# Grouped-query attention of a four-part layer: the next group's first key tile is split over two batches, and one low-part subtraction changes places with a rotation

**Profiler page.** How to read it: one execution, slowest core, us unless ns; L and a number is a source line. 1 busy time by engine, 2 the same in 40 slices (tenths; PEclk the granted TensorE clock), 3 DMA queues, 4 the chain that set the end, 5 groups by cost and what they waited for, 6 DMA issues and landing times.

```text
span 1072.7 us, 14283 instructions
## 1 busy us (share of the span) xinstructions
PE 962.3 (90%) x4851; PEld 739.6 (69%) x4851; DVE 622.4 (58%) x1078; ACT 337.5 (31%) x599; POOL 411.1 (38%) x404
## 2 busy tenths in 40 slices
PE   4899999999998999999999988969999998848891
PEld 4677778877777877778777666727677675346671
DVE  5775664465753565752756655655456554958435
ACT  4322142142241142242231321125555457322220
POOL 4551532431531421620623334355443332617541
PEclk9899999999998999999999998989999997559996
DMA  8020110020100110200200203060000002223347
GB/s 289 11 79 1 48 61 10 4 76 29 50 30 12 40 40 30 79 1 11 75 5 1 70 1 98 1 244 11 11 20 10 0 0 96 79 108 117 129 137 264
DMA packets 37591, 63.77 MB, mean 59 GB/s; under 512 B 5600, under 2 KB 13216, under 8 KB 37408
## 3 DMA queue, kind: packets, MB, share of 16 engines
q1 hardware_dynamic: 32416, 50.70, 13.9%
q0 software_dynamic: 3680, 12.06, 3.4%
q10 hardware_dynamic: 1440, 0.24, 0.1%
HBM read 52.77 MB, written 10.22 MB: 59 GB/s over the span
## 4 chain that ended last, share of the span: by engine, by line
PE 78%; DVE 7%; issue 6%; POOL 5%; DMA 2%; ACT 2%; SPq 0%; ACTq 0%; DVEq 0%; POOLq 0%
PE ps L1303 16%; PE ps L1304 15%; PE ps L1305 15%; PE ps L1515 5%; PE ps L1392 5%; PE ps L1534 5%; PE ps L1400 4%; PE ps L1522 3%; PE ps L1408 2%; PE ps L1502 2%; POOL y_rows L589 2%; POOL rows_in L580 1%; PE ps L1584 1%; DVE at_lo L981 1%; PE ps L1313 1%
## 5 line engine op out<-in xcount | busy, mean ns | idle before, releaser
L481 POOL TENSOR_TENSOR q_t<-rot_a,rot_b 128x512 f32<-128x512 f32 x64 | 82.5, 1288 | 148.5 <-DVE rot_b L906 148.5
L1303 PE MATMUL ps<-wo_hi,at_hi 128*128 128x512 f32 x256 | 108.8, 425 | 18.5 <-DVE at_lo L981 11.8
L904 DVE TENSOR_TENSOR rot_a<-ps,cos 128x512 f32<-128x512 f32 x80 | 55.3, 691 | 115.5 <-PE ps L1305 115.5
L548 POOL TENSOR_TENSOR k_blk<-k_raw,m_full 32x512 f32<-32x512 f32 x64 | 80.8, 1262 | 89.7 <-ACT k_raw L764 85.9
L1303 PE MATMUL ps<-xt_hi,wq_hi 128*128 128x512 f32 x256 | 108.3, 423 | 0.2 <-issue 0.2
L1305 PE MATMUL ps<-xt_hi,wq_lo 128*128 128x512 f32 x256 | 101.7, 397 | 0.0
L1304 PE MATMUL ps<-xt_lo,wq_hi 128*128 128x512 f32 x256 | 101.7, 397 | 0.0
L1305 PE MATMUL ps<-wo_hi,at_lo 128*128 128x512 f32 x256 | 100.3, 392 | 0.0
L1304 PE MATMUL ps<-wo_lo,at_hi 128*128 128x512 f32 x256 | 100.1, 391 | 0.0
L709 ACT ACTIVATE at_hi<-ps 128x512 fp32r<-128x512 f32 x64 | 38.2, 597 | 189.4 <-PE ps L1408 189.4
L986 DVE TENSOR_TENSOR X<-ps,X 128x512 f32<-128x512 f32 x64 | 44.3, 692 | 84.8 <-PE ps L1305 84.8
(11 more groups left out here) (220 smaller groups left out, 2221.1 us busy)
## 6 DMA issues: line engine op xcount, KB each, us to landing
wq_raw<-in_wq SPq DMA_DIRECT2D x8, 1024.0 KB, 5.5
wo_raw<-in_wo SPq DMA_DIRECT2D x8, 1024.0 KB, 5.3
w_raw<-in_we SPq DMA_DIRECT2D x8, 1024.0 KB, 9.4
y_in<-y_rows SPq DMA_DIRECT2D x16, 256.0 KB, 5.7
X<-in_x SPq DMA_DIRECT2D x4, 512.0 KB, 13.3
wk_raw<-in_wk SPq DMA_DIRECT2D x8, 256.0 KB, 3.0
q_t<-in_ctx_t SPq DMA_DIRECT2D x2, 1024.0 KB, 10.6
wv_raw<-in_wv SPq DMA_DIRECT2D x4, 512.0 KB, 4.6
```

What stands on the lines that cost most here:

```text
L481: nc.gpsimd.tensor_tensor(dst, rot_a[:, r % 2, :], rot_b[:, r % 2, :], ALU.add).then_inc(rope_ok, 1)
L548: last = nc.gpsimd.tensor_tensor(k_blk[part, j, grp, :, hd, :], heads(k_raw[part, grp, :]), heads(m_full[part, j, :]), ALU.mult)
L904: nc.vector.tensor_tensor(heads(rot_a[:, r % 2, :]), heads(bank), bcast(cos[:, :], 4), ALU.mult)
L1303: nc.tensor.matmul(dst, w_hi, x_hi, start=start and k == 0, stop=False)
```

**Starting point.**

| what | value |
|---|---|
| median of 3 runs | 1075.96 us |
| the profiled execution's own time | 1074.52 us |
| its span in the trace | 1072.7 us |
| mean granted TensorE clock | 0.948 |
| PE busy | 962.3 us, 90% |
| DVE busy | 622.4 us, 58% |
| ACT busy | 337.5 us, 31% |
| POOL busy | 411.1 us, 38% |
| share of PE in the chain that ended last | 78% |

**Computes.**

```python
def _L0_xattn_ref(query, key, value, mask, Wq, Wk, Wv, Wo):
    q = (query @ Wq).reshape(b, t, h, d)          # h = 32, d = 128
    k = (key @ Wk).reshape(b, t, kv_h, d)         # kv_h = 8
    v = (value @ Wv).reshape(b, t, kv_h, d)
    q = apply_rope(q)
    k = apply_rope(k)
    q = q.reshape(b, t, kv_h, g, d)
    logits = jnp.einsum('btkgd,bTkd->bkgtT', q, k).astype(jnp.float32)
    logits = logits * ATTN_MULT
    logits = MAX_ATTN_VAL * jnp.tanh(logits / MAX_ATTN_VAL)
    logits = jnp.where(m, logits, -1e+30)
    weights = jax.nn.softmax(logits, axis=-1)
    attn = jnp.einsum('bkgtT,bTkd->btkgd', weights, v)
    attn = attn.reshape(b, t, h * d)
    return attn @ Wo
...
x = x + tanh(g_xattn[0]) * _L0_xattn_ref(_layernorm(x), ctx, ctx, mask, Wq, Wk, Wv, Wo)
x = x + tanh(g_ffn[0])   * _L0_ffn_ref(...)
x = x + tanh(g_xattn[1]) * _L1_xattn_ref(...)
x = x + tanh(g_ffn[1])   * _L1_ffn_ref(...)
```

**Change tried.** On VectorE, `lo_of(0)` stands ahead of `rotate(g, 9)`, the last rotation of a group, and the next group's first rotation, `rotate(g + 1, 0)`, stands behind `lo_of(7)`. On TensorE, the 12 matmuls of the next group's first key tile stood together behind `output(6)`; now the first 6 stand ahead of `output(5)` (in batch 6's turn of the loop), the other 6 ahead of `output(6)` (in batch 7's).

```diff
                 rotate(g, 8)
                 scale(0)
                 mask(2)
+                lo_of(0)
                 rotate(g, 9)
-                lo_of(0)
                 for b in range(1, B):
                     scale(b)
                     if b + 2 < B:
                         mask(b + 2)
                     add(b - 1)
-                    if b == B - 1 and not last:
-                        rotate(g + 1, 0)
                     lo_of(b)
                 if not last:
+                    rotate(g + 1, 0)
                     rotate(g + 1, 1)
                 add(B - 1)
...
-            def key_tile(g, half):
+            def key_tile(g, half, first=0, end=KT):
 
-                if half == 0:
+                if half == 0 and first == 0:
                     pe.wait_ge(wkl_ok, CREDIT + g + 1)
                 cols = slice(half * HALF, (half + 1) * HALF)
-                product(ps[:, half, :], [(wk_hi[:, k, :], wk_lo[:, k, :], ct_hi[:, k, cols], ct_lo[:, k, cols])
-                                         for k in range(KT)]).then_inc(kp_mm, 1)
+                last = product(ps[:, half, :], [(wk_hi[:, k, :], wk_lo[:, k, :], ct_hi[:, k, cols], ct_lo[:, k, cols])
+                                                for k in range(first, end)], start=first == 0, stop=end == KT)
+                if end == KT:
+                    last.then_inc(kp_mm, 1)
...
-                def next_keys(half):
+                def next_keys(half, first=0, end=KT):
                     if not last:
-                        pe.wait_ge(rot_ok, CREDIT + 10 * g + 9 + half)
-                        key_tile(g + 1, half)
+                        if first == 0:
+                            pe.wait_ge(rot_ok, CREDIT + 10 * g + 9 + half)
+                        key_tile(g + 1, half, first, end)
...
                     weighted(b)
                     if b + 2 < B:
                         scores(b + 2)
+                    elif b == B - 2:
+                        next_keys(0, 0, KT // 2)
+                    else:
+                        next_keys(0, KT // 2, KT)
                     output(b - 1)
-                    if b == B - 1:
-                        next_keys(0)
                     turn(b)
                 next_keys(1)
                 output(B - 1)
```

**Predicted.** The prediction took TensorE to bound the attention, with only its short gaps to win: 8 us from the key halves and 7 us from the first subtraction, 15 us off 1075.96, giving 1061 us, range 1057 to 1067.

**After the run.** Run time went down by 1.8%.

The changed kernel takes 1057.71 us (median of 5 runs, 1057.09 to 1058.63), against 1075.96 us before. The ratio is 0.9822, with a 95% interval of 0.9804 to 0.9841; on 1075.96 us that is 1056.8 us. It is faster by 18 to 19 us, where 15 us were forecast.

A forecast was written before the change was run, and what follows sets the result against it.

The forecast's parts named there:

- TensorE is the limit: In a 70 us attention stage TensorE is busy 68.11 us; only its short waits for `at_lo` can be won.
- half a key tile each fills 14 gaps of 0.52 us: Before the output products at a group's end, 1.4 us of key matmuls cover each TensorE gap: 7.3 us, counted as 8.
- rounded up to 8 us: At the 14 gaps, weighted sums end a little before their modelled end, so 7.3 us is counted as 8 us.
- `at_lo` of batch 0 comes 1.1 us earlier: At a group's beginning, the output product starts 1.1 us earlier and `turn(1)` 0.88 us earlier; 8 groups give 7 us.
- The last rotary sum on GpSimd: At a group's beginning, it comes 2.1 us later, still ahead of scores(4).
- rotating the next key tile behind `lo_of(7)` costs nothing: At a group's end, TensorE has the second key tile and output(7) to do first, so the move costs nothing.
- the later stages follow unchanged: Behind the attention, the stages follow unchanged.
- The way named for a slower kernel: Denser stream draws clock 0.95 in seven other attention stages: 24.5 us lost against 15 won, 1085 us; slower had chance 0.03.

**Why the prediction was right in its mechanism and too small in its sum.**

The main cause of the measured outcome is that TensorE's holes in front of the output products of batches 5 and 6 are filled: 11.1 of the 16.7 us by which the span shrank. The order of VectorE's first subtraction, `at_lo` of batch 0, gives 6.7 us in seven groups. What else moved the span comes to +1.1 us: +1.7 in the last group, +2.4 behind the attention, -2.0 where the loop jumps back, -0.7 in the other crossings from one group to the next, -0.2 at the start, and -0.1 between. In time, the subtraction moved alone won 4.0 us and the rest of the change alone 14.4 us, against 18 to 19 us for both.

- That TensorE is the limit, and only its short gaps can be won: right. In a 70 us stage of the attention its busy time rose from 68.11 us to 70.00 us.
- That half a key tile each fills 14 gaps of 0.52 us in front of an output product, 7.3 us, rounded up to 8 us as the weighted sums end a little before their modelled end: this is the step that failed. The places and their number were right, and the term was sized too small. With the key halves and the next rotation's move, and the first subtraction as before, the 14 holes gave 11.1 us (0.79 us each), and the kernel took 1060.86 us. The idle time in brackets runs from a modelled end. The true hole is from where the next matmul can start, 0.81 us behind the start of the weighted sums, to where it did start, 1.57 us behind it: 0.76 us. The prediction named the effect and gave it 0.7 us in all instead of 3 to 4. With the whole key tile in one of the two holes only 5.5 us came, so it is the hole that counts and not the work moved.
- That `at_lo` of batch 0 comes 1.1 us earlier, `turn(1)` then waits for the scaling of batch 1, and 0.88 us stay in each of 8 groups: right in the mechanism, with 0.96 us per group measured over turn(0) to turn(2) in seven groups. The eighth did not get it, and the forecast had no such wait: ScalarE stood there 4.5 us for a DMA, in front of the scores, and the 1.0 us that TensorE won it idled away, 2.08 us instead of 1.04. Behind that the clock fell to its lower level and cost another 1.7 us. So the forecast 7 us came as 6.7 us, and the last group gave back 1.7 us. With the subtraction moved alone the kernel won 4.0 us in all. With the DMA wait one batch later the changed kernel took 1052.63 us, and its last group was 4.0 us shorter. The last rotary sum on GpSimd, forecast 2.1 us later, came 1.7 us later behind `at_hi`, and the turns that follow were not longer for it.
- That rotating the next key tile behind `lo_of(7)` costs nothing: right, but it does more. With the halves and without that move the kernel took 1068.82 us against 1060.86: once the key tile no longer stands between output(6) and turn(7), nothing covers the 2.1 us of rotation in front of `at_lo`, and TensorE waits 0.6 us in each of 7 groups. The 2.0 us won where the loop jumps back go with this move as well (1.9 to 2.5 us in the four kernels that have it, none of the other four won more than 0.5 us), and no term of the forecast stood for them.
- That the later stages follow unchanged: missed by 2.4 us in the traces. From the last turn to the end it is 432.5 us before and 434.8 us after, with the same matmuls. The clock stood at its lower level for 100.4 us of that before and for 107.9 us after. Among the eight traces it was 432.5 and 432.8 us in two (before, and the change with the first subtraction put back), and 434.3 to 435.8 us in six, one of which is the kernel before with a later DMA wait, and these six have the longer low clock. So the difference is the clock's, but what decides it stays open: with one trace of each kernel it is not shown that it belongs to the kernel, as 29 executions of the kernel before spread over 5.8 us.
- The way named for a slower kernel, that the denser stream would draw a low clock in all stages, did not happen: away from the loop's jump and the last group the attention kept 1.00. The low clock stood behind TensorE's pauses, as at the loop's jump in both kernels, and there it cost 1.2 us less than before (1.7 against 2.9 us).

The forecast was 1061 us in a range from 1057 to 1067. The median, 1057.71 us, lies at its low end and the ratio's 1056.8 us just below it. In the traces the 15 us forecast came as 16.7: 3.1 us more from the key halves, 0.3 us less from the subtraction, and 1.1 us lost in all the rest. None of that rest was forecast: 3.0 us won, most of it at the loop's jump, against 4.1 us lost in the last group and behind the attention. That it came to no more than 1.1 us is luck. The medians are 1.5 us further apart than the traces, which is within the spread of the kernel before.

**What to carry to other kernels.**

Where TensorE waits between two kinds of matmul, measure the hole from start to start (against a place in the trace where the same operations follow each other without a wait), and not from the end of the busy bar: here 0.76 to 0.79 us instead of 0.52, which over 14 places is 3 to 4 us. Filler from a later stage is worth its hole and no more, so cut it to the number of holes. When it is moved, look at what it used to cover at its old place: here a rotation of 2.1 us had to move with it, and without that the kernel took 1068.82 us instead of 1060.86, 4.4 us of it as a plain wait.

**What the runs showed of the hardware.**

- The clock fell to its lower level, 1.2 GHz, behind or within pauses of TensorE in an otherwise dense stream: at pauses of 1.02 and 2.06 us with four matmuls between (0.77 over 335 to 350 us), behind 2.45 us (0.89 over 325 to 340 us), behind 2.08 us and, with the subtraction moved alone, behind 2.06 us (0.86 over 12 us each). With the whole key tile in one hole it fell at the loop's pause of 1.99 us and not behind the last group's of 1.90 us (1.00 over 590 to 602 us). That the pause and not something else calls it forth is only shown for the last group, where both went together when the DMA wait did.
- Where TensorE's loop jumps back it stands still for nothing that the profile names, once in the run: 1.99 to 2.60 us in one piece in four traces, and 3.08 to 3.74 us in two pieces in the other four.
- The stages behind the attention took 432.5 or about 435 us for the same work, with 100 or about 108 us at the lower clock, and the difference is as large as the change's effect on the last group.
